# Four moves in the opening, the first pieces and the tail of a cross-attention, self-attention and FP4 block

**Profiler page.** The page is one execution under the profiler, slowest core; times in us unless marked ns, Lnnn a source line. Parts: engine busy times, 40 slices in busy tenths (PEclk is TensorE's granted clock), DMA queues, the critical chain, the costliest instruction groups (busy, mean ns, idle before and its releaser), DMA issues.

```text
span 563.7 us, 10945 instructions; the slowest of 8 cores (560.1 to 563.7 us)
## 1 busy us (share of the span) xinstructions
PE 548.5 (97%) x4009; PEld 439.9 (78%) x4009; DVE 414.6 (74%) x534; ACT 388.8 (69%) x696; POOL 345.4 (61%) x273
## 2 busy tenths in 40 slices
PE   7899999999999999999999999999999999999997
PEld 6676888887787777888777877888877888787775
DVE  3888778888779777988778777888675656447663
ACT  4798687767676678767667677876666767675351
POOL 2549777767556777767556678766555566786000
PEclk9899999999999999999999999999999999999999
DMA  8530000200020010200020102000020340010000
GB/s 206 168 94 29 2 1 1 53 1 1 0 55 9 13 56 10 43 1 2 0 58 3 54 15 45 9 1 2 0 37 1 68 135 0 1 52 3 0 2 6
DMA packets 29956, 17.44 MB, mean 31 GB/s; under 512 B 19064, under 2 KB 27088, under 8 KB 29904
## 3 DMA queue, kind: packets, MB, share of 16 engines
q1 hardware_dynamic: 29504, 16.42, 11.4%
q10 hardware_dynamic: 400, 0.31, 0.3%
HBM read 14.50 MB, written 2.23 MB: 30 GB/s over the span
## 4 chain that ended last, share of the span: by engine, by line
PE 87%; DVE 6%; ACT 3%; DMA 2%; issue 1%; SPq 0%; DVEq 0%; ACTq 0%
PE ps L598 34%; PE ps L731 19%; PE ps L714 10%; PE ps L715 10%; PE ps L681 7%; DMA v<-ctx_T 2%; PE ps L747 1%; PE ps L769 1%; DVE wk_raw L1379 1%; ACT sa_p L1234 1%; PE ps L604 1%; PE ps L757 1%; ACT ctx_hi L1121 1%; DVE negmp L1307 0%; ACT prob L1068 0%
## 5 line engine op out<-in xcount | busy, mean ns | idle before, releaser
L562 POOL TENSOR_TENSOR acc<-acc,prob 128x512 f32<-128x512 f32 x216 | 289.8, 1341 | 92.8 <-ACT prob L1068 65.9
L1307 DVE TENSOR_REDUCE negmp<-ps 128x2 f32<-128x1024 f32 x128 | 150.9, 1221 | 94.4 <-PE ps L681 94.2
L1011 ACT ACTIVATE ks<-ps,bT 64x512 fp32r<-64x512 f32 x128 | 87.5, 684 | 117.2 <-PE ps L598 115.5
L1068 ACT ACTIVATE prob<-ps 128x512 f32<-128x512 f32 x256 | 135.4, 602 | 5.8 <-PE ps L715 5.1
L714 PE MATMUL ps<-q,ks 128*128 128x256 f32 x512 | 128.9, 287 | 0.6 <-ACT prob L1068 0.6
L715 PE MATMUL ps<-q,k 68*128 68x256 f32 x512 | 126.9, 283 | 0.0
L731 PE MATMUL ps<-prob,v 128*64 128x256 f32 x1024 | 118.1, 382 | 0.1
L1277 DVE SCALAR_TENSOR_TENSOR ks<-ps,bT,ks 64x512 fp32r<-64x512 f32 x128 | 95.9, 749 | 7.8 <-ACT ks L1011 5.6
L714 PEld LDWEIGHTS ps<-q,ks 128*128 128x128 f32 x512 | 97.9, 191 | 3.8 <-issue 2.2
L731 PEld LDWEIGHTS ps<-prob,v 128*64 128x64 f32 x1024 | 70.5, 137 | 37.2 <-ACT prob L1068 0.9
L715 PEld LDWEIGHTS ps<-q,k 68*128 68x128 f32 x512 | 98.0, 192 | 1.1
(11 more groups left out here) (193 smaller groups left out, 453.1 us busy)
## 6 DMA issues: line engine op xcount, KB each, us to landing
v<-ctx_T SPq DMA_DIRECT2D x6, 512.0 KB, 11.0
wq_raw<-L_xattn_Wq SPq DMA_DIRECT2D x4, 256.0 KB, 4.2
wv_raw<-L_xattn_Wv SPq DMA_DIRECT2D x4, 256.0 KB, 4.2
ff_w<-ctx_T SPq DMA_DIRECT2D x2, 512.0 KB, 12.4
wo<-L_xattn_Wo SPq DMA_DIRECT2D x8, 128.0 KB, 2.3
wk_raw<-L_xattn_Wk SPq DMA_DIRECT2D x3, 256.0 KB, 3.2
gate_rounded<-ff_w SPq DMA_DIRECT2D x22, 32.0 KB, 1.7
up_rounded<-ff_w SPq DMA_DIRECT2D x22, 32.0 KB, 1.7
```

The costliest lines, as they stand in the source:

```text
L562: pool.tensor_tensor(acc[:, u % 2, :], before, prob[:, b % PRING, :], ALU.add).then_inc(acc_ok, 1)
L1011: act.activation(ks[heads[h], g % KRING, h, :], bank_of("k", g)[heads[h], :], ACT.Identity, bias=bkT[heads[h], j:j + 1]).then_inc(khi_ok, 1)
L1068: act.activation(prob[:, b % PRING, :], bank_S(b), ACT.Exp).then_inc(exp_ok, 1)
L1307: dve.tensor_reduce(negmp[:, slot_q(pair_of(u)), :, qt, at], maxima_banks[qt], AX.X, ALU.max, negate=True)\
```

**Old kernel.**

| what | value |
|---|---|
| median, lowest and highest of three runs | 562.75, 562.29, 564.53 us |
| profiled execution: its time, span of its slowest core | 565.39 us, 563.7 us |
| busy: TensorE, VectorE, ScalarE, GpSimd | 548.5, 414.6, 388.8, 345.4 us |
| chain that ended last, by engine | TensorE 87%, VectorE 6%, ScalarE 3%, DMA 2% |
| VectorE idle ahead of the maxima at 69.66 us, behind step 3 | 3.51 us |
| tail: ScalarE copies of `pT2` and `pT3` | 541.17 to 542.25 us |
| tail: second output product (`rows_out(1)`) on TensorE | starts at 542.71 us |

**Task.**

```python
x = x + xattn(layernorm(x), ctx, ctx, Wq, bq, Wk, bk, Wv, bv, Wo, bo)   # 16 heads of 64, 256 queries, 4096 keys
x = x + attn(layernorm(x), W_q, W_k, W_v, W_down_kv, W_up_k, W_up_v, W_o)  # 16 heads of 16, latent keys, decay
x = x + ffn(layernorm(x), w_gate, w_up, w_down)  # weights and rows rounded to FP4 in blocks of 16

# attn: latent = (k + v) @ W_down_kv; scores = qh @ (latent @ W_up_k).T / sqrt(256) * exp(-0.01 |i - j|)
#       out = softmax(scores) @ (latent @ W_up_v) @ W_o
# ffn:  q4(w) = grid value nearest to w / (max|block| / 6), times that scale
```

**Modification.** The first rounding share's steps 3 and 4 run at step 3 of the loop and no longer at step 1. ScalarE makes the high part of the first value weights ahead of the first keys' high part. `q_second(0)` runs behind the maxima of the third piece (g == 2) and no longer behind those of the first. The last turned probabilities `pT3` are copied by VectorE, behind `rw`, and no longer by ScalarE.

```diff
--- before.py
+++ after.py
@@ -279,6 +279,8 @@
         def round_ops(n):
 
             c = n // ROUND_EVERY
+            if n in (1, 3):
+                return [(0, op) for op in ((0, 1, 2) if n == 1 else (3, 4))]
             return [(c, op) for op in ROUND_AT.get(n % (2 * ROUND_EVERY), ())] if 0 <= c < NW else []
 
         query_at = {PPC * first_unit(j) - 7: j for j in range(2, PAIRS)}
@@ -390,12 +392,12 @@
 
         WARM = {"x": 24, "k": 1, "m": 2, "y": 2, "x2T": 9, "lat": 3, "pT0": 2, "x3T": 18, "gate": 2, "hT": 18, "res": 3}
         V_STEPS = ["ln", "ln1", "ln2", "ln3", "rstd", "xn2_0", "xn2", "s0", "n0", "s1", "n1", "s2", "n2", "s3", "n3", "pT0",
-                   "pT1", "rl", "rw", "ow", "so", "ln4", "ln5", "rstd3", "xn3_0", "xn3"] + x_ops + ["h"] + h_ops + ["res"]
+                   "pT1", "rl", "rw", "pT3", "ow", "so", "ln4", "ln5", "rstd3", "xn3_0", "xn3"] + x_ops + ["h"] + h_ops + ["res"]
         v_at = {name: i + 1 for i, name in enumerate(V_STEPS)}
-        A_STEPS = ["sd2"] + [f"p{i}" for i in range(H // 2)] + ["pT2", "pT3", "sd3", "x1s", "eg"]
+        A_STEPS = ["sd2"] + [f"p{i}" for i in range(H // 2)] + ["pT2", "sd3", "x1s", "eg"]
         a_at = {name: i + 1 for i, name in enumerate(A_STEPS)}
         P_STEPS = [f"s{i}" for i in range(4)] + [f"pT{i}" for i in range(4)] + ["o", "gate", "up"]
-        turned_at = lambda i: (t_v, v_at[f"pT{i}"]) if i < 2 else (t_a, a_at[f"pT{i}"])
+        turned_at = lambda i: (t_a, a_at["pT2"]) if i == 2 else (t_v, v_at[f"pT{i}"])
         p_at = {name: i + 1 for i, name in enumerate(P_STEPS)}
 
         cols = lambda w, t: w.rearrange("(k p) n -> p k n", p=P)[:, :, t * QUAD:(t + 1) * QUAD]
@@ -959,6 +961,7 @@
             for kt in range(KT):
                 last = mm(dst[:, tiles(kt)], rw[:, tiles(kt)], ident[:, :], start=True, stop=True)
             last.then_inc(w_ps, 1)
+            pe.wait_ge(*turned_at(2))
             pe.wait_ge(*turned_at(3))
             rows_out(1).then_inc(t_p, 1)
             dst = begin("t", "x1")
@@ -1134,11 +1137,11 @@
                 .then_inc(xnT_h, 1)
             wq_high(0)
             context_high(1)
+            wv_high(0)
             act.wait_ge(bias_ok, 1)
             k_high(0)
             q_first(0, (0, 1), (1, 0))
             q_out(0)
-            wv_high(0)
             context_high(2)
             k_high(1)
             wk_high(1)
@@ -1233,10 +1236,8 @@
                     act.wait_ge(t_v, v_at[f"n{i // 2}"])
                 done(act.activation(pr[:, i, :], sc[:, i, :], ACT.Exp, bias=s_neg[:, i:i + 1],
                                     accum_out=s_l[:, i:i + 1]), f"p{i}")
-            for i in range(2, 4):
-                act.wait_ge(t_p, p_at[f"pT{i}"])
-                done(act.activation(pT[:, i % 2, i // 2 * 4:i // 2 * 4 + 4, :].rearrange("p a b -> p (a b)"),
-                                    ps[:, pT_bank[i], :], ACT.Copy), f"pT{i}")
+            act.wait_ge(t_p, p_at["pT2"])
+            done(act.activation(pT[:, 0, 4:8, :].rearrange("p a b -> p (a b)"), ps[:, pT_bank[2], :], ACT.Copy), "pT2")
             copy_out("rT", rT[:, :], bank_of("t", "rT")[:, 0:D])
             act.wait_ge(t_v, v_at["ln5"])
             done(act.activation(sd[0:OWN, 0:1], mv[0:OWN, 0, 1:2], ACT.Sqrt, bias=eps[0:OWN, 0:1]), "sd3")
@@ -1516,7 +1517,7 @@
                 maximum(g, 1)
                 if g < 2:
                     k_low(g)
-                if g == 0:
+                if g == 2:
                     q_second(0)
             unit_max(0)
             rows(0)
@@ -1632,6 +1633,8 @@
             shape = [P, H // 2, 2, SD]
             done(dve.tensor_tensor(of_head(rw[:, :]), s_r[:, :].unsqueeze(2).unsqueeze(3).to_broadcast(shape),
                                    half_of[:, :].unsqueeze(1).unsqueeze(3).to_broadcast(shape), ALU.mult), "rw")
+            dve.wait_ge(t_p, p_at["pT3"])
+            done(dve.tensor_copy(pT[:, 1, 4:8, :].rearrange("p a b -> p (a b)"), ps[:, pT_bank[3], :]), "pT3")
             dve.wait_ge(t_p, p_at["o"])
             dve.wait_ge(*freed("t", "rT"))
             done(dve.tensor_tensor(ow[:, :], ps[:, 4, 0:D], rT[:, :], ALU.mult), "ow")
```

**Predicted.** TensorE, busy 97% of the span, was taken to set the end through its idle time in the opening, first pieces and tail. 562.75 + 1.7 (opening) - 1.1 (rounding) = 563.3 us, expected between 561.0 and 565.2.

**After the run.** The edit cost 0.53% of the run time.

| | before | after |
|---|---|---|
| median, lowest and highest (16 runs each) | 564.03, 562.29, 566.69 us | 567.14, 564.54, 569.74 us |
| ratio after to before, 95% interval | | 1.0053, 1.0033 to 1.0074 |
| profiled execution: its time, span of its slowest core | 565.39, 563.7 us | 567.75, 565.8 us |
| median span of the eight profiled cores | 560.5 us | 562.05 us |
| busy: TensorE, VectorE, ScalarE, GpSimd | 548.5, 414.6, 388.8, 345.4 us | 549.5, 416.2, 388.5, 345.6 us |

A forecast was written before the change was run, and what follows sets the result against it.

The forecast's parts named there:

- The chain: Opening: pair 0's query parts hold ScalarE's query copies of pair 1 about 2.1 us, delaying the fourth piece's keys and maxima.
- about 1.7 us: Opening: delay of the fourth piece's maxima and the first scores, from 2.1 less 0.47 us of idle.
- The early value weights: Opening: they remove TensorE's 1.11 us wait at the first value product; counted as nothing.
- the later wait: Opening: TensorE's wait for the fourth piece's keys, said to swallow the 1.11 us gained at the first value product.
- gapless: Opening: VectorE works without a gap, so the query parts behind the third piece's maxima end again at about 31.0 us.
- The rounding: First pieces: steps of 1.66 and 1.53 us leave step 1, should just fit step 3's idle 3.51 us; 1.1 us back.
- The feared way to a clear loss: Step 3: 3.2 us of rounding do not fit and delay the next maxima; about 566 us; slower given 0.10.
- The tail: End of the kernel: the last copy on VectorE changes nothing; TensorE reaches the second output product at 542.71, ScalarE copies done 542.25.
- The starting point: Whole kernel: 562.75 us, the time before the change from which the forecast sum counts.
- the 563.3 forecast: Whole kernel: 562.75 + 1.7 - 1.1 = 563.3 us, within the noise; within 0.5% given 0.83.

**Why the prediction was wrong.**

The main cause of the measured loss is the new place of pair 0's second query parts (`q_second(0)`, the low parts that VectorE makes). With them put back and the three other moves kept, the kernel took 563.98 us against 563.69 before (ratio 0.9986, 0.9966 to 1.0005), where the full change was at 1.0053 (1.0033 to 1.0074). Moved alone they gave 1.0070 (1.0049 to 1.0091).

**The chain was right, its price was not.** The forecast said that ScalarE's query copies of pair 1 would start 2.1 us later and that, less the 0.47 us for which the fourth piece's keys behind them had waited anyway, this piece's maxima and the first scores would come about 1.7 us later. Counted from the first maxima of the slowest core, the copies started after 12.32 us and no longer after 10.55, which is 1.8 us more, and the fourth piece's maxima came 1.3 us later: the same chain with a somewhat smaller start, as the query parts took 1.44 us at their new place and not 1.84. (That the copies stood until 30.95 us by the clock of the trace, where about 31.0 was forecast, is luck: the first maxima of the two slowest cores lay 0.3 us apart.) But TensorE then had idled 2.66 us, and its clock fell to the lower level. The forecast priced everything behind the wait at the rate of the kernel before; four key projections took 2.07 us there, and 1.20 at the upper level. The stretch from those maxima to the first scores grew from 6.2 us to 7.4 to 8.4. This is the term of the sum that failed: "about 1.7 us" for the first scores measured 2.6 to 3.6 us. With 2.6 us of matmuls whose result nobody reads put into TensorE's idle time, and the maxima just as late on six of eight profiled cores, the stretch was back at 6.2 us on all eight and the median core span went from 562.1 to 560.5 us (before: 560.4). So the clock is shown to be a cause of its own, and not only a sign of the wait.

**The early value weights were counted as nothing.** The forecast held that the wait of 1.11 us ahead of the first value product, which they remove, would be swallowed by the later wait. In fact they shorten that later wait: without them the query parts' move brings the maxima 2.5 us late, with them 1.3, because VectorE otherwise idles 1.15 us ahead of the second piece's maxima. The forecast's claim that VectorE's work ahead of the query parts would stay gapless held only thanks to them. Moved alone they took 0.5 us from the opening of seven of eight profiled cores. Against that, GpSimd's low part of the weights now meets VectorE's low part of the context. Where the two overlap badly, VectorE's pair of subtractions takes 2.37 us and not 1.28, and the first maxima come about 1.1 us later. This shows on 8 of 40 profiled cores with the early weights and on none of 24 without.

In the profile of the kernel after, this happened on the slowest core alone (565.8 us; 561.6 to 563.4 on the others). It is not all of that core's lag: its first maxima came 3.3 to 4.2 us later than on the others, the long pair is 1.1 us of it, and VectorE's work on its rows of `x` had started 1.2 to 2.3 us later than on the others, as they landed late. The slowest core before was as late (first maxima at 18.31 us, against 18.63 after) without any long pair. Five of the eight long pairs fell on such late cores, so the delay hits the cores that are timed more often than the others; why the two go together is not shown. With the weights moved alone the median core was 0.3 us shorter and the slowest 0.9 us longer, with a ratio of 1.0010 (0.9987 to 1.0033) that leaves the sum open.

The Trainium skill (SBUF — State Buffer, SBUF: two separate sides) says that of a VectorE instruction with two SBUF inputs and a GpSimd instruction, the one that starts first has the shared port pair for the whole instruction and the other waits. The durations agree: on the slowest core with the weights moved alone, VectorE's pair began at 14.55 us, GpSimd's subtraction ended at 16.38 and the pair only at 16.92.

**The rounding was right.** Forecast: 1.1 us back, and the moved steps just fit at step 3. Measured: 1.3 us back on every core; moved alone, the two steps brought the kernel to 562.06 us from 563.69, a ratio of 0.9965 (0.9942 to 0.9988). The feared way to a clear loss, rounding that does not fit, did not come; the forecast looked for the loss in the wrong place. (Its price for that way, about 566 us, is not what its terms give: 562.75 + 1.7 + 3.2 - 1.1 is 566.5.)

**The tail was as forecast.** The stretch behind the loop took 37.2 to 37.3 us before and after on fifteen of sixteen profiled cores. The copy on VectorE was not run alone.

The sum, for a core: 1.3 us late, 1.2 to 2.3 by the clock, 1.3 back, which makes 1.2 to 2.3 us. The median core span over all runs went from 560.4 us (runs of the kernel before beside the experiments) to 562.1, 1.7 more. The slowest core, which is what is timed, went from 562.0 to 565.35 us in the median. The part above 1.7 goes with the early value weights: on average the slowest core stood 2.6 to 3.4 us above the median core of its run in the five kernels that have them, and 1.6 to 2.1 in the three that do not. How much of it is the long pair stays open. The spread of the clock's loss alone does not make it: with the query parts moved alone the slowest core stood 1.9 us above the median core.

The starting point was low as well. The forecast counted from 562.75 us, the median of three runs; sixteen runs of the same kernel gave 564.03. Of the 3.8 us between the 563.3 forecast and the 567.14 measured, 1.3 us is this and 2.5 us is the change.

**What to carry to other kernels.**

When a move makes TensorE wait, look behind the wait too: a wait of some 2.7 us cost 1.3 us of delay here, and 1.2 to 2.3 us more in the work that ran at the lower clock. An operation that is moved because it "is not needed yet" may hold a counting semaphore that another engine waits on; follow the count and not the data. And where the slowest of eight cores is timed, look at the slowest core and not at the typical one: the early weights took 0.5 us from the opening of most cores and added 1.1 us on one in five, more often on cores that were late already, and the time showed no gain.

**What the runs showed of the hardware.**

The granted clock went to its lower level after TensorE had idled 2.66 us in one piece: on two cores the maxima right behind the wait already took 1.22 us, on the other six these took 0.73 and the projections behind them 1.70 to 2.08. The stretch behind grew by 1.2 to 2.3 us on all eight cores of the kernel after, and on none once the idle time was filled with 2.6 us of matmuls whose result nobody reads. Eleven filling calls appear as 22 records and took 2.62 us, 21 calls as 42 records and 4.85 us, so a filling matmul of float32 with 128 columns costs about 0.23 us (4.85 / 21).

Two VectorE subtractions of 128x512 with both inputs in SBUF took 1.28 us beside an idle GpSimd and up to 2.38 beside a GpSimd subtraction of the same size; GpSimd's took 1.27 us alone and 1.80 where it came second.
